# Moving one link of a scan step one step ahead: decay products, exponential and spreading in a Mamba-2 decoder layer

## The chip, the cores and the metric

The kernel runs on one core of a Trainium2 chip. The metric is the device time of one execution in microseconds (us); lower is better. The core has a matrix engine (TensorE, PE in the profile; its weight loads are PEld), VectorE (DVE), ScalarE (ACT), GpSimd (POOL) and a queue that issues transfers (SyncE, SP). Each engine runs its own list of instructions in order and waits for the others by semaphores.

## The reference

One decoder layer over 2 x 1024 tokens of 256 values: a Mamba-2 block with a gated MLP, then cross attention to 77 context tokens, then a second gated MLP with integer weights; each is added to its input and normalised. The change touches the state space scan of the first block alone:

```python
dt = softplus(dt + dt_bias); dA = exp(dt * -exp(A_log))
def step(h, inputs):                       # one token
    h = h * dA_t[:, :, None, None] + einsum('bh,bn,bhp->bhpn', dt_t, B_t, x_t)
    y = einsum('bhpn,bn->bhp', h, C_t)
y = y + D * x
y = rmsnorm(y * silu(z), ssm_norm_w) @ out_proj_w.T
```

There are 8 heads of 64 values and 128 states.

## The kernel before, in words

The kernel computes the scan in chunks of 128 tokens. There are 8 chunks for each of two batches, so 16 steps n, the batches in turn: step n = 2c + b treats chunk c of batch b. For each head, step n needs the 128 x 128 matrix exp(sum of the log decays between two tokens), times the masked products of C and B ("gram"). It is made in a row of four operations on four engines:

- POOL, `spread_decay(n)`: it copies the step's log decays (high and low part, L551) and spreads them by a select over 128 columns into `a_upper` (L553).
- PE, the decay products: four matmuls of 512 columns, `a_upper` against a triangle of ones, into two PSUM banks, `decay_psum` (in the profile L1382, psum<-parts,later_high).
- ACT, the exponential of these banks in place (L815).
- DVE, the masking: `decay = decay_psum * gram` (L1133).

With it PE makes the step's intra products (L1539, 8 heads, each in two passes). Beside them a step has the inter product, C against the state of the chunk before (psum<-work, x2, just after the cb copy), and for step n-1 the transposes of the gated values (L1499), the gain product that updates the state (psum<-work, x2 again) and the output projection (12 matmuls, psum<-wout_high or wout_low). L1382 is the line of a helper, so these products are told apart by their operands.

PE's order in step n is: decay products n, inter product n, transposes n-1, gain product n-1, intra products n, projection n-1. ACT's order is: the cb copy n (L813, B and C of the step's chunk into a small buffer), exponential n, and then `finish_step(n-1)`: the high half of the transposed gated values (L789), a square with its sum (L792) and, behind a wait for projection n-1, the mixed copy (L797), which drains it. The inter product n waits for the cb copy n. DVE's order in step n is: sum and gate of step n-1 (L1108, L1113), the weighted values (L1129), the masking n (L1133), the low half of the transposed gated values n-1 (L1101), and three updates (L1140, L1146, L1149). POOL's is: `spread_decay(n)`, the weighing for step n-1 (L563), the skip sum n-1 (L569) and the skip product n (L591).

`decay_psum`, `a_upper` and `decay` have one buffer each. `steps(engine, first, count, peeled, last)` runs over the chunks: the first is written out, the others are a hardware loop of two steps, and the last `last` chunks are written out again. There is no transfer in a step.

Of the kernel before, what the change touches and what calls it, by code (L numbers as in the profile page):

```python
# [24 lines left out]
TILES = TOKENS // P  # L25
CHUNKS = LENGTH // P
# [7 lines left out]
SSM_HEADS = 8  # L34
# [63 lines left out]
def steps(engine, first, count, peeled=1, last=0):  # L98


    yield from range(first, first + peeled)
    with engine.Fori(first + peeled, count - last) as i:
        yield i
    yield from range(count - last, count)


def need(engine, semaphore, count):

    if not isinstance(count, int) or count > 0:
        engine.wait_ge(semaphore, count)  # L110
# [11 lines left out]
def decoder_program(nc, d):  # L122
# [8 lines left out]
    with ctx:  # L131
# [175 lines left out]
        def bank(k, n=512):  # L307
            return psum[:, 512 * k:512 * k + n]
# [104 lines left out]
        def per_row(a, n):  # L413

            return a.unsqueeze(1).broadcast_to([P, n, a.shape[1]])

        def step_of(c, b):

            return BATCH * c + b, CHUNKS * b + c
# [56 lines left out]
        def _(pool):  # L476
# [70 lines left out]
            def spread_decay(n, tile):  # L547


                need(pool, decay_filled, n)  # L550
                nc.gpsimd.tensor_copy(a_step, log_parts[:, tile]).then_inc(a_copied, 1)  # L551
                wait_alone(pool, a_copied, n + 1)
                nc.gpsimd.affine_select(out=a_upper.rearrange("p a h t -> p (a h) t"),  # L553
                                        in_=per_head(a_step.rearrange("p a h -> p (a h)"), P), compare_op=ALU.is_ge,
                                        fill=0.0, base=0, pattern=[[0, 2 * SSM_HEADS], [1, P]], channel_multiplier=-1) \
                    .then_inc(a_upper_ready, 1)
# [16 lines left out]

            pool.wait_ge(conv_filled, CONV_TILES * BLOCKS)
            pool.wait_ge(z_filled, TILES)
            for c in steps(pool, 0, CHUNKS):
                for b in range(BATCH):
                    n, tile = step_of(c, b)
                    last = step_of(c, 0) if b else step_of(c - 1, BATCH - 1)
                    spread_decay(n, tile)  # L580
                    if isinstance(n, int) and n == 0:
                        pool.wait_ge(taps_done, PAIR_TAPS * PAIRED * BLOCKS)
                        pool.wait_ge(halo_done, 1 + PAIRED * (BLOCKS - 1))
                        pool.wait_ge(t_filled, 6 * BLOCKS)
                        nc.gpsimd.memset(state, 0.0).then_inc(state_zeroed, 1)
                        pool.wait_ge(t_drained, 5 * BLOCKS)
                    else:
                        weigh_state(n - 1, last[1])
                        add_skip(n - 1)
                        pool.wait_ge(y_skipped, n)  # L590
                    nc.gpsimd.tensor_tensor(xd, xtok[:, tile, :].rearrange("p (h e) -> p h e", h=SSM_HEADS), skip, ALU.mult) \  # L591
                        .then_inc(xd_ready, 1)

            first = slice(0, BLOCK_TILES)
            pool.wait_ge(gated_squared, step_of(BLOCK_TILES - 1, 0)[0] + 1)
# [78 lines left out]
        def _(act_e):  # L674
# [110 lines left out]
            def finish_step(n, tile, between=None):  # L785

                act_e.wait_ge(gatedT_filled, n + 1)
                need(act_e, mixed_filled, n)
                nc.scalar.copy(gatedT_high, bank(6).rearrange("p (k s) -> p k s", s=P)).then_inc(gatedT_ready, 1)  # L789
                act_e.wait_ge(gated_ready, n + 1)  # L790
                need(act_e, gated_squared, n)
                nc.scalar.activation(bank(2), gated, ACT.Square, accum_out=gated_ss[:, bass.ds(tile, 1)]) \  # L792
                    .then_inc(gated_squared, 1)
                if between:
                    between()
                act_e.wait_ge(mixed_filled, n + 1)
                nc.scalar.copy(mixed[:, tile, :], bank(7, DIM)).then_inc(mixed_drained, 1)  # L797
# [6 lines left out]
            act_e.wait_ge(taps_done, PAIR_TAPS * PAIRED * BLOCKS)  # L804
            act_e.wait_ge(halo_done, 1 + PAIRED * (BLOCKS - 1))
            act_e.wait_ge(t_filled, 6 * BLOCKS)
            for c in steps(act_e, 0, CHUNKS):
                for b in range(BATCH):
                    n, tile = step_of(c, b)
                    last = step_of(c, 0) if b else step_of(c - 1, BATCH - 1)  # L810

                    need(act_e, gain_filled, n - 1)
                    nc.scalar.copy(cb_step[:, b], cb[:, tile]).then_inc(cb_copied, 1)  # L813
                    act_e.wait_ge(decay_filled, n + 1)
                    nc.scalar.activation(decay_psum, decay_psum, ACT.Exp).then_inc(decay_ready, 1)  # L815
                    if not (isinstance(n, int) and n == 0):
                        finish_step(n - 1, last[1])

            def square_hs(i):

# [557 lines left out]
        def _(pe):  # L1378
# [127 lines left out]
                                              (wout_high[:, k, :], wout_low[:, k, :])) for k in range(INNER // P)]) \  # L1506
                    .then_inc(mixed_filled, 1)

            for c in steps(pe, 0, CHUNKS):
                for b in range(BATCH):  # L1510
                    n, tile = step_of(c, b)
                    first = isinstance(n, int) and n == 0

                    pe.wait_ge(a_upper_ready, n + 1)
                    need(pe, mask_ready, n)
                    for h in range(2):
                        heads = slice(h * SSM_HEADS // 2, (h + 1) * SSM_HEADS // 2)
                        last = product(bank(h), [(later_high, a_upper[:, part, heads, :]) for part in range(2)])
                    last.then_inc(decay_filled, 1)

                    pe.wait_ge(cb_copied, n + 1)
                    pe.wait_ge(state_zeroed, 1)
                    need(pe, state_ready, n - 1)
                    need(pe, y_decayed, n)
                    product(bank(3), [(cb_step[:, b, 0, :], state[:, b].rearrange("p h e -> p (h e)"))]) \
                        .then_inc(inter_filled, 1)
                    if not first:
                        transpose_gated(n - 1)

                        pe.wait_ge(xw_ready, n)  # L1530
                        need(pe, state_ready, n - 1)
                        product(bank(5), [(cb_step[:, 1 - b, 1, :], xw.rearrange("p h e -> p (h e)"))]) \
                            .then_inc(gain_filled, 1)

                    pe.wait_ge(mask_ready, n + 1)
                    pe.wait_ge(xdt_ready, n + 1)
                    need(pe, y_summed, n)
                    for h in range(SSM_HEADS):
                        last = nc.tensor.matmul(bank(4)[:, h * HEAD_DIM:(h + 1) * HEAD_DIM], decay[:, h, :], xdt[:, h, :],  # L1539
                                                start=True, stop=True)  # L1540
                    last.then_inc(intra_filled, 1)
                    if not first:
                        project_gated(n - 1)
            transpose_gated(TILES - 1)
# [286 lines left out]
```

## Time and profile before

| | us |
|---|---|
| median of 3 runs | 620.65 (618.7 to 623.22) |
| the profiled execution | 618.48 |
| its span, first to last instruction | 616.6 |
| mean granted clock of TensorE | 0.951 of full speed |
| busy: PE, DVE, ACT, POOL | 86%, 64%, 43%, 40% of the span |
| inter product of step 2 to that of step 15 | 136.36 to 225.95 |

Times in the rows are microseconds from the span's start. Busy times of PE are modelled, since its matmuls are pipelined: one matmul's end lies beyond the start of the next.

### The profile page before, as it was taken

The page shows a single profiled execution, that of the slowest core. Times are in us where ns is not written, and L with a number is a line of the kernel's source. Part 1 is how long each engine was busy: PE and PEld are TensorE (multiplying, and loading weights), DVE is VectorE, ACT ScalarE, POOL GpSimd, SP SyncE. Part 2 cuts the span into 40 slices and gives each one's busy share as a digit, 9 for nine tenths or more (in the row PEclk, how much of TensorE's full clock was granted, in tenths as well). Part 3 has the DMA queues.
Part 4 walks back from the last instruction along what each step waited for, and adds up shares of the span by engine and source line. Part 5 has one row for each costly group of instructions (what it writes and reads, how often), then busy time and mean ns, then how long its engine had stood idle before and what let it go on. Part 6 is the DMA issues. An engine that isn't in the chain of part 4 may idle for free.

```text
span 616.6 us, 9058 instructions
## 1 busy us (share of the span) xinstructions
PE 532.7 (86%) x3220; PEld 453.2 (73%) x3220; DVE 395.1 (64%) x689; ACT 268.0 (43%) x517; POOL 243.6 (40%) x204
## 2 busy tenths in 40 slices
PE   1879897389999995979799976689999989999994
PEld 1668786357776774868687765589999968988884
DVE  1689877779999999445452416477787645456252
ACT  4477677434344437524231412355655524132230
POOL 2091100399888975345442713000070005343241
PEclk9989999599999996989899987899999989999998
DMA  8300002000000006000000000000000000010011
GB/s 293 58 2 2 0 1 95 0 2 1 0 0 0 0 0 238 1 1 0 2 0 1 0 1 0 1 2 1 2 2 1 1 0 1 2 35 35 1 35 35
DMA packets 11197, 13.08 MB, mean 21 GB/s; under 512 B 5402, under 2 KB 9754, under 8 KB 10778
## 3 DMA queue, kind: packets, MB, share of 16 engines
q1 hardware_dynamic: 11162, 12.62, 6.3%
q8 instruction: 22, 0.36, 0.2%
q14 instruction: 13, 0.11, 0.1%
HBM read 10.35 MB, written 2.26 MB: 20 GB/s over the span
## 4 chain that ended last, share of the span: by engine, by line
PE 68%; DVE 14%; issue 5%; ACT 5%; POOL 5%; DMA 1%; SPq 0%; DVEq 0%; ACTq 0%; POOLq 0%
PE psum L1382 50%; PE psum L1666 5%; DVE work L1045 5%; PE psum L1539 4%; POOL act_low L624 3%; PE psum L1653 2%; DMA wide<-in_ctx 1%; PE psum L1408 1%; DVE work L1133 1%; PE psum L1421 1%; ACT psum L815 1%; POOL keys_low L646 1%; PE psum L1553 1%; DVE late L1289 1%; DVE hT_low L993 1%
## 5 line engine op out<-in xcount | busy, mean ns | idle before, releaser
L624 POOL TENSOR_TENSOR act_low<-late,act_high 128x512 fp32r<-128x512 f32 (+1 forms) x48 | 69.3, 1447 | 41.2 <-ACT act_high L860 41.2
L852 ACT ACTIVATE late<-psum 128x512 f32<-128x512 f32 (+1 forms) x48 | 28.6, 597 | 124.4 <-PE psum L1382 124.4
L1219 DVE TENSOR_TENSOR late<-late,psum 128x512 f32<-128x512 f32 x44 | 30.0, 685 | 47.2 <-PE psum L1382 39.9
L1193 DVE TENSOR_TENSOR late<-psum,stream 128x256 f32<-128x256 f32 x32 | 13.4, 425 | 71.6 <-PE psum L1382 64.9
L1045 DVE SCALAR_TENSOR_TENSOR work<-work,vec 128x512 f32<-128x512 f32 x72 | 53.6, 814 | 0.0
L487 POOL TENSOR_SCALAR block_in_rstd<-cross_mean_var 128x4 f32<-128x4 f32 x4 | 0.8, 193 | 116.6 <-DVE cross_mean_var L1327 116.5
L1539 PEld LDWEIGHTS psum<-work 128*128 128x128 f32 x256 | 29.9, 192 | 14.2 <-DVE work L1133 14.2
L1382 PE MATMUL psum<-hT_high,ffn_gu_high 128*128 128x512 f32 x96 | 38.5, 401 | 0.5 <-DVE stream L1317 0.5
L1382 PE MATMUL psum<-mlp_down_high,act_high 128*128 128x256 f32 x96 | 31.6, 329 | 8.1 <-POOL act_low L624 8.1
L1382 PE MATMUL psum<-hT_high,ffn_gu_low 128*128 128x512 f32 x96 | 38.2, 398 | 0.0
L1382 PE MATMUL psum<-hT_low,ffn_gu_high 128*128 128x512 f32 x96 | 38.1, 397 | 0.0
L487 POOL TENSOR_SCALAR block_rstd<-block_mean_var 128x4 f32<-128x4 f32 x8 | 1.5, 192 | 92.5 <-DVE block_mean_var L1202 92.5
L1666 PEld LDWEIGHTS psum<-values,probT 128*128 128x128 f32 (+1 forms) x320 | 37.4, 192 | 0.8 <-ACT probT L922 0.8
L1666 PE MATMUL psum<-values,probT 128*128 128x51 f32 (+2 forms) x320 | 37.2, 273 | 0.5 <-ACT probT L922 0.5
L1382 PE MATMUL psum<-hT_high,mlp_gu_high 128*128 128x512 f32 x88 | 36.4, 414 | 1.4 <-DVE hT_low L993 1.4
L929 ACT ACTIVATE prob<-prob 128x616 f32<-128x616 f32 x32 | 23.0, 719 | 32.6 <-DVE prob L1293 32.6
L553 POOL TENSOR_SCALAR_AFFINE_SELECT parts<-work 128x2048 fp32r<-128x2048 f32 x16 | 36.2, 2265 | 2.1
L1382 PE MATMUL psum<-hT_low,mlp_gu_high 128*128 128x512 f32 x88 | 35.5, 404 | 0.0
L1382 PE MATMUL psum<-hT_high,mlp_gu_low 128*128 128x512 f32 x88 | 35.4, 402 | 0.0
L1382 PE MATMUL psum<-work 128*128 128x512 f32 x62 | 33.1, 615 | 2.3 <-ACT work L813 2.2
L1289 DVE TENSOR_REDUCE late<-psum 128x8 f32<-128x616 f32 x32 | 25.4, 793 | 14.7 <-PE psum L1382 14.7
L1539 PE MATMUL psum<-work 128*128 128x64 f32 x256 | 31.4, 276 | 2.6 <-DVE work L1133 1.7
(211 smaller groups left out, 1642.5 us busy)
## 6 DMA issues: line engine op xcount, KB each, us to landing
stream<-in_x SPq DMA_DIRECT2D x4, 512.0 KB, 10.0
out<-late SPq DMA_DIRECT2D x4, 512.0 KB, 2.9
ffn_gu<-in_ffn_gu SPq DMA_DIRECT2D x1, 1536.0 KB, 8.5
mlp_gu<-in_mlp_gu SPq DMA_DIRECT2D x1, 1408.0 KB, 6.1
wide<-in_win SPq DMA_DIRECT2D x1, 1288.0 KB, 8.6
mlp_down<-in_mlp_down SPq DMA_DIRECT2D x1, 768.0 KB, 4.4
ffn_down<-in_ffn_down SPq DMA_DIRECT2D x1, 768.0 KB, 9.9
wide<-in_wout SPq DMA_DIRECT2D x1, 512.0 KB, 8.8
```

Of the source, the lines that this page charges most:

```text
L553: nc.gpsimd.affine_select(out=a_upper.rearrange("p a h t -> p (a h) t"), in_=per_head(a_step.rearrange("p a h -> p (a h)"), P), compare_op ...
L624: nc.gpsimd.tensor_tensor(act_low[0:rows, m, :], act[0:rows, m % 2, :], act_high[0:rows, m, :].bitcast(f32), ALU.subtract).then_inc(p.act_ ...
L852: nc.scalar.activation(silu_gate[0:rows, m % 2, :], bank(2 + 2 * (m % 2))[0:rows], ACT.Silu) \
L929: nc.scalar.activation(prob[:, n % 2, heads, :], prob[:, n % 2, heads, :], ACT.Exp, scale=float(HD) ** -0.5) \
L1045: nc.vector.scalar_tensor_tensor(conv[:, m + u, :], raw[:, m + u, k:k + BLOCK], conv_w[:, conv_place[m + u], k:k + 1], conv[:, m + u, :], ...
L1193: nc.vector.tensor_tensor(summed[:, t, :], bank(down_bank(p, i, t), DIM), stream[:, BLOCK_TILES * i + t, :], ALU.add).then_inc(p.summed, 1)
L1219: nc.vector.tensor_tensor(act[:, m % 2, :], silu_gate[:, m % 2, :], bank(3 + 2 * (m % 2)), ALU.mult) \
L1289: nc.vector.tensor_reduce(top, scores, AX.X, ALU.max).then_inc(max_ready, 1)
L1382: last = nc.tensor.matmul(out, lhsT, rhs, start=k == 0, stop=k == len(pairs) - 1)
L1539: last = nc.tensor.matmul(bank(4)[:, h * HEAD_DIM:(h + 1) * HEAD_DIM], decay[:, h, :], xdt[:, h, :], start=True, stop=True)
L1653: last = nc.tensor.transpose(bank(4 + f % 2)[0:rows, k * P:(k + 1) * P], flat[:, begin:begin + rows], ident)
L1666: last = nc.tensor.matmul(bank(6)[:, at:at + count * VW], probT[0:rows, j, :], values[b][0:rows, j, 0:count, :].rearrange("p h e -> p (h e)"),
```

## The change

The four operations lose their common place at the head of a step. The decay products of step n+1 are issued in step n, between intra products n and projection n-1. The exponential n+1 goes between the square and the mixed copy of `finish_step(n-1)`, in step 0 behind the cb copy. `spread_decay(n+1)` goes to the end of step n on POOL. Those of step 0 stand ahead of the loops. The last chunk is written out on these three engines, since the last step has no step after it. DVE's list is unchanged.

```diff
+        def next_tile(c, b):
+            return step_of(c, 1)[1] if b == 0 else step_of(c + 1, 0)[1]
...
+            spread_decay(0, 0)
+            for c in steps(pool, 0, CHUNKS, last=1):
...
-                    spread_decay(n, tile)
...
                     nc.gpsimd.tensor_tensor(xd, ...).then_inc(xd_ready, 1)
+                    if not last_step(n):
+                        spread_decay(n + 1, next_tile(c, b))
...
+            def exponential(n):
+                act_e.wait_ge(decay_filled, n + 1)
+                nc.scalar.activation(decay_psum, decay_psum, ACT.Exp).then_inc(decay_ready, 1)
+            exponential(0)
+            for c in steps(act_e, 0, CHUNKS, last=1):
...
                     nc.scalar.copy(cb_step[:, b], cb[:, tile]).then_inc(cb_copied, 1)
-                    act_e.wait_ge(decay_filled, n + 1)
-                    nc.scalar.activation(decay_psum, decay_psum, ACT.Exp).then_inc(decay_ready, 1)
-                    if not (isinstance(n, int) and n == 0):
+                    if isinstance(n, int) and n == 0:
+                        exponential(1)
+                    elif last_step(n):
                         finish_step(n - 1, last[1])
+                    else:
+                        finish_step(n - 1, last[1], lambda: exponential(n + 1))
...
+            def fill_decay(n):
+                pe.wait_ge(a_upper_ready, n + 1)
+                need(pe, mask_ready, n)
+                for h in range(2):
+                    heads = slice(h * SSM_HEADS // 2, (h + 1) * SSM_HEADS // 2)
+                    last = product(bank(h), [(later_high, a_upper[:, part, heads, :]) for part in range(2)])
+                last.then_inc(decay_filled, 1)
+            fill_decay(0)
+            for c in steps(pe, 0, CHUNKS, last=1):
...
-                    pe.wait_ge(a_upper_ready, n + 1)
-                    need(pe, mask_ready, n)
-                    for h in range(2):
...
                     last.then_inc(intra_filled, 1)
+                    if not last_step(n):
+                        fill_decay(n + 1)
                     if not first:
                         project_gated(n - 1)
```

## Rows read from the trace of the kernel before

**Rows 1.** Busy times by step: stretch, length, then PE, PEld, DVE, ACT, POOL, PEclk.
```profile
178.25:184.70 6.45, 6.45 (x40) 4.93 (x40) 6.03 (x9) 2.54 (x6) 5.96 (x5) 1.00 0.00 0
184.70:192.01 7.31, 6.79 (x41) 4.92 (x41) 6.81 (x9) 3.27 (x7) 6.31 (x6) 1.00 0.00 0
sum 13.76, PE 13.24 PEld 9.86 DVE 12.84 ACT 5.82 POOL 12.28; mean PE 6.62 PEld 4.93 DVE 6.42 ACT 2.91 POOL 6.14
```
**Rows 2.** Chain of waits, steps 9 and 10: start, us, what.
```profile
184.81 1.02 ACT psum L815
...
187.26 2.00 PE psum L1539 x16
...
191.32 0.41 ACT work L813
```
**Rows 3.** Timeline, steps 8 to 10: start, us, engine, line, operation, [idle before].
```profile
183.56 0.28 PE L1382 MATMUL psum<-wout_high,gatedT_low 128*128 128x256 f32 x1
...
184.24 0.41 ACT L813 COPY work<-wide 128x256 f32 x1
...
184.70 1.12 PE L1382 MATMUL psum<-work 128*128 128x512 f32 x2
...
185.41 2.27 POOL L553 TENSOR_SCALAR_AFFINE_SELECT parts<-work 128x2048 fp32r<-128x2048 f32 x1
...
187.12 0.68 DVE L1101 TENSOR_TENSOR gatedT_low<-psum,gatedT_high 128x512 fp32r<-128x512 f32 x1
...
189.07 0.36 PE L1382 MATMUL psum<-wout_high,gatedT_high 128*128 128x256 f32 x1
...
190.41 0.28 PE L1382 MATMUL psum<-wout_high,gatedT_low 128*128 128x256 f32 x1
...
190.52 1.11 PE L1382 MATMUL psum<-parts,later_high 128*128 128x512 f32 x4
...
192.01 1.10 PE L1382 MATMUL psum<-work 128*128 128x512 f32 x2 [0.38 <-ACT work L813]
...
197.33 0.28 PE L1382 MATMUL psum<-wout_high,gatedT_low 128*128 128x256 f32 x1
```
**Rows 4.** Waits in the scan: who waited for whom, us in all, times, longest.
```profile
ACT mixed L797 <- PE psum L1382: 44.3, 14, 3.4
```
**Rows 5.** Timeline, steps 0 and 1, and the inter products of steps 2 and 15.
```profile
121.71 1.76 PE L1382 MATMUL psum<-parts,later_high 128*128 128x512 f32 x4
...
123.50 1.01 ACT L815 ACTIVATE psum<-psum 128x1024 f32<-128x1024 f32 x1
...
125.82 2.00 PE L1539 MATMUL psum<-work 128*128 128x64 f32 x16 [1.15 <-DVE work L1133]
...
127.63 1.19 PE L1382 MATMUL psum<-parts,later_high 128*128 128x512 f32 x4
...
128.66 1.02 PE L1382 MATMUL psum<-work 128*128 128x512 f32 x2
...
130.23 0.66 PE L1499 MATMUL psum<-con,work 128*128 128x128 f32 x4 [0.55 <-DVE work L1113]
...
130.72 1.02 PE L1382 MATMUL psum<-work 128*128 128x512 f32 x2
...
131.97 2.00 PE L1539 MATMUL psum<-work 128*128 128x64 f32 x16 [0.22 <-DVE work L1133]
...
136.36 1.10 PE L1382 MATMUL psum<-work 128*128 128x512 f32 x2
...
225.95 1.13 PE L1382 MATMUL psum<-work 128*128 128x512 f32 x2
```
**Rows 6.** Busy times and clock behind the scan and in the attention; columns as above.
```profile
232.00:234.00 2.00, 0.00 (x0) 0.00 (x0) 1.93 (x5) 1.72 (x7) 0.00 (x0) 1.00 0.00 0
...
236.00:238.00 2.00, 0.85 (x4) 0.85 (x5) 1.59 (x3) 2.00 (x5) 1.73 (x3) 0.50 0.92 337
...
396.00:398.00 2.00, 0.28 (x2) 0.03 (x1) 1.15 (x2) 1.66 (x2) 0.00 (x0) 1.00 0.00 0
```

More of the change, by code:

```diff
@@ L415, in per_row, with last_step @@
             return a.unsqueeze(1).broadcast_to([P, n, a.shape[1]])
+        def last_step(n):
+            return isinstance(n, int) and n == TILES - 1
+        def next_tile(c, b):
+            return step_of(c, 1)[1] if b == 0 else step_of(c + 1, 0)[1]
         def step_of(c, b):
@@ L575, in _ @@
             pool.wait_ge(z_filled, TILES)
-            for c in steps(pool, 0, CHUNKS):
+            spread_decay(0, 0)
+            for c in steps(pool, 0, CHUNKS, last=1):
                 for b in range(BATCH):
@@ L806, in _ @@
             act_e.wait_ge(t_filled, 6 * BLOCKS)
-            for c in steps(act_e, 0, CHUNKS):
+            def exponential(n):
[3 more added lines that the diff above has]
+            for c in steps(act_e, 0, CHUNKS, last=1):
                 for b in range(BATCH):
@@ L1507, in project_gated @@
                     .then_inc(mixed_filled, 1)
-            for c in steps(pe, 0, CHUNKS):
+            def fill_decay(n):
[7 more added lines that the diff above has]
+            for c in steps(pe, 0, CHUNKS, last=1):
                 for b in range(BATCH):
@@ L1512, in _ @@
                     first = isinstance(n, int) and n == 0
-                    pe.wait_ge(a_upper_ready, n + 1)
-                    need(pe, mask_ready, n)
-                    for h in range(2):
-                        heads = slice(h * SSM_HEADS // 2, (h + 1) * SSM_HEADS // 2)
-                        last = product(bank(h), [(later_high, a_upper[:, part, heads, :]) for part in range(2)])
-                    last.then_inc(decay_filled, 1)
                     pe.wait_ge(cb_copied, n + 1)
```

## The prediction

> **What bounds the kernel now.** I read the busy shares of the whole span first; they cover stages with different limits and say nothing yet about the scan. Then its stretches, cut at the starts of two neighbouring steps: step 8 (178.25 to 184.70) takes 6.45 us and step 9 (184.70 to 192.01) 7.31, a pair 13.76. In step 8 PE is busy throughout, in step 9 for 6.79 us; VectorE is busy 12.84 us of the pair and GpSimd 12.28, so nothing but PE is full [rows 1]. The chain of waits in this stretch is PE work, except at two places of each pair: once the way exponential, masking, intra products (ScalarE L815, VectorE L1133, PE L1539), and once ScalarE's mixed copy, its cb copy, the inter product [rows 2]. The change aims at the first. The second decides, so I measured both on the timeline [rows 3].
>
> Place one, in odd steps. The exponential of step 9 starts at 184.81, when the decay products have ended, the masking follows it, and the intra products wait for the masking until 187.26, behind inter product, transposes and gain product, which PE makes meanwhile. From the inter product's start to the end of the output projection (the last projecting matmul's start + 0.28) step 9 takes 190.69 - 184.70 = 5.99 us and step 10 takes 197.61 - 192.01 = 5.60. So the exponential on the path costs 0.39 us in every odd step; in an even one I count nothing.
>
> Place two, in every step. The mixed copy of step n-1 waits for the projection, the last PE work of step n; the cb copy of step n+1 stands behind it in ScalarE's order; and the inter product of step n+1 waits for that copy. From the projection's end to the next inter product it is 184.70 - 183.84 = 0.86 us into odd steps (cb copy 184.24 to 184.65, inter product at once) and 192.01 - 190.69 = 1.32 into even ones, where the loop jumps back. I call this the tail. Today PE makes the next decay products in it: four matmuls, that end 0.94 us after the projection (190.52 + 1.11 against 190.69). They fill the short tail and leave 0.38 us idle in the long one, which the row of the inter product puts down to the cb copy. ScalarE, meanwhile, waited 44.3 us in 14 times for the projection, with the cb copy behind the wait [rows 4].
>
> **The change part by part.** *Spreading on GpSimd.* Written out, GpSimd's own order is the same before and after (copy and select of step n+1 after the skip product of step n); only the loop's boundary moves. It costs nothing while GpSimd is in time: the select for step 10 ran 185.41 to 187.68, and the decay products will want it when the intra products of step 9 end, about 189.05: 1.4 us to spare. If that cover went, the decay products and everything behind them would wait by the difference. GpSimd is busy 6.14 us a step [rows 1], so a longer step leaves it more room. Two more unrolled steps on three engines: between nothing and the 0.46 us by which the tail with the loop's jump is longer than the one without; I take nothing.
>
> *Exponential one step ahead.* On ScalarE it moves from behind the cb copy to ahead of the mixed copy, whose wait is what is queued behind it. It takes 1.01 us, and starts when the decay products end, while the projection then still takes 190.69 - 189.07 = 1.62: it hides with half a microsecond to spare. Masking now finds its input long ready, so the 0.39 us of the odd steps go. What is late next is VectorE's list, busy 6.42 us a step [rows 1], of the 7.63 that come out below.
>
> *Decay products ahead of the projection.* This is the price. They leave the tail, which stays as long as it is, since ScalarE's copies make it, and they enter the stretch from inter product to projection, where PE has no wait for them to fill: the projection's input, the low half, was ready at 187.12 + 0.68 = 187.80, 1.27 us before the first projecting matmul. Each step so gets longer by their whole 0.94 us; behind intra products they once ended 1.00 us after them (127.63 + 1.19 against 125.82 + 2.00) [rows 5], so 0.94 to 1.00. I take 0.94, from the row in the steady state.
>
> The steps become: even (tail into an odd one) 5.60 + 0.94 + 0.86 = 7.40, odd 5.60 + 0.94 + 1.32 = 7.86, a pair 15.26 instead of 13.76. From the inter product of step 2 to that of step 15 it is now 225.95 - 136.36 = 89.59 us [rows 5]; after it is 7 x 7.40 + 6 x 7.86 = 98.96: **+9.4**.
>
> *First steps.* ScalarE now does the exponential of step 0 ahead of its cb copy, and that of step 1 ahead of the cb copy of step 1, with no projection to hide it. By the rows of the start [rows 5], the inter product of step 0 comes at 124.95 and the intra products at 126.05; decay products to 128.85, exponential to 129.9, cb copy to 130.2, inter product of step 1 at 130.25, where it was 128.66. Of that only part is lost, since PE today waits for the gated values until 130.23: now the transposes follow the inter product at 131.27, the gain product 0.49 us later and the intra products 1.0 after that, at 132.75 for 131.97, 0.78 late; with the decay products of step 2, 0.94 more, the inter product of step 2 is **1.7** late. Ends: 0.8, if VectorE's late values hide the rest, to 2.0.
>
> *Last step.* It loses its masking wait: **-0.4**; nothing is added.
>
> Sum: 9.4 + 1.7 - 0.4 = 10.7 us. Bounds: if 0.23 us of the long tail (PE's start after the copy, 192.01 against 191.73, less the 0.05 it takes elsewhere) are its own jump and get hidden now, six times, 1.4 less; with 1.00 for the products and 0.05 more to wake PE after an idle, 13 x 0.11 = 1.4 more; the first steps take 0.9 off or add 0.3. So 8.4 to 12.4. The profiled execution took 618.48 us (span 616.6 and 1.9 around it) and becomes 629.2; the median of the runs is 2.2 higher, 620.65, and by it the time is 631.3. I forecast 631.
>
> **The rivals.** *Faster: the exponential is what binds.* The chain's way from exponential to intra products (184.81 to 187.26) leaves the path, and the decay products find cover in their new place. That gain is at most what PE loses there, 0.39 in eight odd steps, 3.1 us: 617.5. It decides only if the projection would otherwise have waited for the low half by 0.94 us or more after the intra products; the rows show it ready 1.27 us early. 4%.
>
> *Within 1%: half of the products stay hidden*, because the tail shrinks when PE waits in it for longer, or because VectorE's long updates run elsewhere and quicken the gating. All of the jump's 0.46 us in six even steps and a start without loss would leave 10.7 - 2.8 - 1.7 = 6.2 us, 626.9, just at the edge. 8%.
>
> *Far slower: the clock falls.* PE now idles about 1.1 us in each step. Behind the scan PE has no matmul from 232 to 234 us, at a clock of 1.00 (2.4 GHz), and from 236 on it stands at 0.50 (1.2 GHz) [rows 6]. The four decay products of step 0, made while the clock came up, took 1.76 us, against 1.11 [rows 3, 5]: by that ratio a step's 6.54 us of PE work would grow by 3.8 and 13 steps by 50 us, to 681. Against it: in a stretch of the attention PE was busy 0.28 us of 2.00, at 1.00 [rows 6]. 3%. The Trainium skill (TensorE: Matmul & The Clock Gate, A second HAM failure mode: psum-queue depth-cycling) tells of a kernel in which short idle times between groups of matmuls made the clock swing between its two levels; that rule speaks against this change, and the stretch at 1.00 with an idle PE speaks against it here.
>
> *Slower by more: ScalarE or GpSimd falls behind*, the mixed copy waiting for the exponential or the products for the select. The room is 0.5 and 1.4 us; each 0.2 us beyond costs 13 x 0.2 = 2.6, some 634 to 638. 7%.
>
> **How the numbers follow.** The forecast (8.4 to 12.4 us more) has 78%, and the rivals 4, 8, 3 and 7. The runs of before lie from 618.7 to 623.2, so a median may stand two microseconds off: I take 625.5 to 636, which leaves out the faster case, the clock and the edges of the others. One per cent, 6.2 us, is about what this measurement tells from no change. Slower by more than that: 78 + 3 + 7 and a little of the edge, 0.87; within it 0.11, the faster case with the rest of its chance among it; faster 0.02, where that case meets a tail without its jump (3.1 + 2.8 = 5.9 us).
>
> **What would show it.** Right: the stretch from inter product to projection at about 6.5 us in every step; PE idle 0.9 and 1.3 us before the inter products, released by the cb copy; no wait of L1539 for the masking; pairs of 15.3 us; the clock at 1.00 throughout; all stages after the scan as before, shifted. Wrong: decay products that wait for the select, a mixed copy behind the exponential, or a tail under 0.8 us. The forecast fails as a whole if the cb copy doesn't release the inter product.

## The result, and the profile after

| | before | after |
|---|---|---|
| median, us | 621.93 (618.7 to 623.22, 4 runs) | 638.75 (635.08 to 639.76, 4 runs) |
| ratio, 95% interval | | 1.0268 [1.0206, 1.033] |
| the profiled execution, its span | 618.48, 616.6 | 639.69, 638.0 |
| mean granted clock of the profiled execution | 0.951 | 0.934 |
| inter product of step 2 to that of step 15 | 89.59 | 102.89 |

The kernel became slower by 16.8 us. The forecast was 10.7 more, so the direction was right; the forecast time, 631, lies 7.8 us below the median, and the median lies outside the stated range of 625.5 to 636. The two profiled executions differ by more than the medians do (21.4 us of span), because that of before lies 3.4 us under its median and that of after 0.9 over. Where runs of a kernel lay over 1.5% above its fastest one and at a lower clock, as two of the first experiment's four did, its ratio leaves them out.

The busy times of two neighbouring steps after, cut at their inter products (stretch, length, then PE, PEld, DVE, ACT, POOL, PEclk), answer to [rows 1]:

```profile
189.85:198.00 8.15, 6.80 (x40) 5.05 (x40) 8.01 (x10) 2.89 (x6) 5.92 (x6) 1.00 0.00 0
198.00:205.78 7.78, 6.49 (x41) 5.16 (x41) 6.21 (x8) 2.99 (x6) 6.53 (x6) 1.00 0.00 0
sum 15.93, PE 13.29 PEld 10.21 DVE 14.21 ACT 5.88 POOL 12.45; mean PE 6.65 PEld 5.11 DVE 7.11 ACT 2.94 POOL 6.23
```

The odd step (the second) takes 7.78 us for a forecast of 7.86. The even one takes 8.15 for 7.40, and in it VectorE is busy for 8.01 us, where the two steps of before had 6.03 and 6.81 [rows 1]. Its list of instructions is the same. Two rows of the chain of waits after (start, us, what) replace [rows 2]:

```profile
189.06 2.49 DVE work L1147
...
197.54 0.42 ACT work L829
```

ScalarE's cb copy (L829 now) is still on it. The exponential is not; a VectorE instruction that the forecast did not cost at all, the weighted values (L1147; L1129 before), stands in its place. The timeline of the same stretch (start, us, engine, line, operation, [idle before]) answers to [rows 3]:

```profile
188.37 0.19 POOL L559 COPY work<-hs 128x16 f32 x1
188.45 0.69 DVE L1131 TENSOR_TENSOR work<-work,wide 128x512 f32<-128x512 f32 x1 [0.34 <-DVE work L1126]
188.70 2.31 POOL L561 TENSOR_SCALAR_AFFINE_SELECT parts<-work 128x2048 fp32r<-128x2048 f32 x1
189.06 2.49 DVE L1147 TENSOR_TENSOR work<-wide,dt 128x512 f32 x1
189.85 1.10 PE L1400 MATMUL psum<-work 128*128 128x512 f32 x2 [1.28 <-ACT work L829]
192.74 2.00 PE L1559 MATMUL psum<-work 128*128 128x64 f32 x16 [0.49 <-DVE work L1151]
194.55 1.18 PE L1400 MATMUL psum<-parts,later_high 128*128 128x512 f32 x4
196.53 0.71 DVE L1131 TENSOR_TENSOR work<-work,wide 128x512 f32<-128x512 f32 x1
196.64 0.66 POOL L559 COPY work<-hs 128x16 f32 x1
197.17 0.68 DVE L1147 TENSOR_TENSOR work<-wide,dt 128x512 f32 x1
197.44 2.27 POOL L561 TENSOR_SCALAR_AFFINE_SELECT parts<-work 128x2048 fp32r<-128x2048 f32 x1
198.00 1.12 PE L1400 MATMUL psum<-work 128*128 128x512 f32 x2 [0.86 <-ACT work L829]
```

Two things are to be seen. PE stands idle 1.28 us before the even step's inter product and 0.86 before the odd one's, released by the cb copy: the tail, as forecast (1.32 and 0.86). And the weighted values take 2.49 us where GpSimd's select has started 0.36 us ahead of them, and 0.68 where they start 0.27 ahead of it. Where they are long they end 0.54 us after the select does (191.55 against 191.01), masking starts late, at 191.48, and the intra products wait 0.49 for it. One view over all sixteen shows that this is new for this line: its rows, before and then after (count, shortest, median and longest in ns).

```profile
L1129 DVE TENSOR_TENSOR work<-wide,dt x16: 677/682/691, 121.5 to 226.4; 128x512 f32 x14, 128x512 f32<-128x512 f32 x2
```

```profile
L1147 DVE TENSOR_TENSOR work<-wide,dt x16: 676/685/2490, 122.1 to 244.9; 128x512 f32 x14, 128x512 f32<-128x512 f32 x2
```

The long ones are six, all in even steps (4, 6, ... 14). I call this the hold-up. Why does it strike here now? In the waits of before (who waited for whom, us in all, times, longest) GpSimd's copy ahead of the select stood behind the decay products in 13 of the 16 steps, and after in two only:

```profile
POOL work L551 <- PE psum L1382: 4.5, 13, 0.5
```

```profile
POOL work L559 <- PE psum L1400: 1.8, 2, 1.1
```

That wait, some 0.35 us long (4.5 / 13), kept the select just behind the weighted values. With the decay products made a step ahead it is gone, and which of the two starts first goes with a tenth of a microsecond: at 188.37 the copy comes 0.08 us ahead of the gate (L1131) and takes 0.19; at 196.64 it comes 0.11 behind it and takes 0.66, which puts the select behind the weighted values.

The waits of the scan after (same columns) answer to [rows 4]:

```profile
ACT psum L820 <- PE psum L1400: 45.5, 16, 5.8
...
PE psum L1400 <- ACT work L829: 17.1, 16, 1.5
...
PEld psum L1559 <- DVE work L1151: 8.9, 7, 1.7
...
ACT mixed L807 <- PE psum L1400: 6.5, 14, 0.5
```

ScalarE's long wait is now the exponential's, and the mixed copy behind it waits 0.5 us at most: there was room for the exponential. The start after, with the inter products of steps 0, 1, 2 and 15, answers to [rows 5]:

```profile
125.81 1.12 PE L1400 MATMUL psum<-work 128*128 128x512 f32 x2 [1.49 <-ACT work L829]
...
132.94 2.07 PE L1400 MATMUL psum<-work 128*128 128x512 f32 x2 [1.41 <-ACT work L829]
...
142.78 1.10 PE L1400 MATMUL psum<-work 128*128 128x512 f32 x2 [0.96 <-ACT work L829]
...
245.67 1.12 PE L1400 MATMUL psum<-work 128*128 128x512 f32 x2 [0.77 <-ACT work L829]
```

The same two matmuls take 1.12, 2.07 and 1.10 us: the clock fell here. Busy times and granted clock of three stretches of the start (columns as in the first view), beside [rows 6]:

```profile
126.00:128.00 2.00, 2.00 (x11) 1.35 (x11) 1.73 (x3) 0.00 (x0) 1.94 (x3) 0.89 0.00 0
...
134.00:136.00 2.00, 2.00 (x7) 1.37 (x6) 0.00 (x0) 0.10 (x1) 0.00 (x0) 0.50 0.00 0
...
138.00:140.00 2.00, 2.00 (x17) 1.92 (x16) 1.39 (x2) 0.00 (x0) 2.00 (x2) 1.00 0.02 4
```

The clock falls between 127 and 128 us, behind the first of PE's two waits for the cb copy. The second, ahead of 132.94, comes when it stands at 0.50 (1.2 GHz) already; at 138 it is back at 1.00 (2.4 GHz).

So the span grew by 21.4: 0.6 ahead of the scan, 5.8 to the inter product of step 2 (142.78 - 136.36 - 0.59), 13.3 from there to that of step 15, and 1.7 in the last step and all behind it.

### The profile page after: what moved, and what is told of

It reads as the page before. It is cut to its first block, busy times and chain, and to the rows that moved or that the text cites. A ratio compares the mean times of both kernels' runs of the same rounds, so it can differ in the third digit from the quotient of the medians.

```text
span 638.0 us, 9047 instructions
## 1 busy us (share of the span) xinstructions
PE 539.8 (85%) x3220; PEld 462.5 (72%) x3220; DVE 403.3 (63%) x689; ACT 268.6 (42%) x517; POOL 244.5 (38%) x204
## 4 chain that ended last, share of the span: by engine, by line
PE 68%; DVE 15%; issue 5%; ACT 5%; POOL 3%; DMA 1%; DVEq 1%; SPq 0%; POOLq 0%; ACTq 0%
PE psum L1400 51%; PE psum L1688 5%; PE psum L1559 3%; DVE work L1063 3%; POOL act_low L634 3%; DVE work L1147 2%; PE psum L1675 2%; PE psum L1439 2%; DMA wide<-in_ctx 1%; PE psum L1426 1%; DVE work L1151 1%; DVE work L1167 1%; POOL keys_low L656 1%; PE psum L1517 1%; DVE work L1126 1%
## 5 line engine op out<-in xcount | busy, mean ns | idle before, releaser
L1063 DVE SCALAR_TENSOR_TENSOR work<-work,vec 128x512 f32<-128x512 f32 x72 | 55.8, 843 | 0.0
L1400 PE MATMUL psum<-work 128*128 128x512 f32 x62 | 35.0, 648 | 17.1 <-ACT work L829 17.1
L1559 PEld LDWEIGHTS psum<-work 128*128 128x128 f32 x256 | 31.8, 198 | 13.8 <-DVE work L1151 8.9
L1400 PE MATMUL psum<-mlp_down_high,act_high 128*128 128x256 f32 x96 | 33.8, 352 | 8.1 <-POOL act_low L634 8.1
L820 ACT ACTIVATE psum<-psum 128x1024 f32<-128x1024 f32 x16 | 16.1, 1008 | 45.5 <-PE psum L1400 45.5
```

The source lines that it names most:

```text
L1063: nc.vector.scalar_tensor_tensor(conv[:, m + u, :], raw[:, m + u, k:k + BLOCK], conv_w[:, conv_place[m + u], k:k + 1], conv[:, m + u, :], ...
L1400: last = nc.tensor.matmul(out, lhsT, rhs, start=k == 0, stop=k == len(pairs) - 1)
```

## The experiments

Three theories went into them. **A, the tail**: the inter product waits for the cb copy, the copy stands behind the mixed copy, and the decay products are no longer there to fill that time; the price is 0.94 us a step. **B, the hold-up**: GpSimd's select, freed of its wait, starts ahead of VectorE's weighted values, which then take 2.49 us; about 0.7 us in each of six even steps. **C, the start**: with the exponentials of steps 0 and 1 ahead of the first two cb copies PE waits 1.49 and 1.41 us, and the clock falls behind the first of these waits. Each kernel is compared with runs of before on the same chip; "scan" is the time from the inter product of step 2 to that of step 15 in its profiled execution (before 89.59, after 102.89).

**The cb copy ahead (A).** In after, cb copy n+1 goes ahead of exponential n+1.

```diff
+            def copy_cb(n, b, tile):
+                need(act_e, gain_filled, n - 1)
+                nc.scalar.copy(cb_step[:, b], cb[:, tile]).then_inc(cb_copied, 1)
+            def ahead(n, b, tile):
+                copy_cb(n, b, tile)
+                exponential(n)
+            ahead(0, 0, 0)
...
-                    nc.scalar.copy(cb_step[:, b], cb[:, tile]).then_inc(cb_copied, 1)
...
-                        finish_step(n - 1, last[1], lambda: exponential(n + 1))
+                        finish_step(n - 1, last[1], lambda: ahead(n + 1, 1 - b, next_tile(c, b)))
...
```

> The changed kernel, but the cb copy of step n+1 stands ahead of the exponential of step n+1 on ScalarE, so no longer behind the wait for the projection; that of step 0 ahead of the exponential of step 0. Theory A (the tail: decay products left the cover of ScalarE's mixed copy and cb copy, and the inter product waits for these): the inter product follows the projection without a wait, a step from inter product to inter product is 6.5 to 6.9 us instead of 7.4 to 8.1, inter product of step 2 to that of step 15 is 85 to 90 us instead of 102.9, and the time is 615 to 622. Rival B (VectorE and GpSimd with their shared stretches set the length of the step): steps stay at 7.4 or more, 630 or more. Rival C (the clock at the start is most of it): steps as in the changed kernel, only the first steps quicker, 633 to 635.

Measured: ratio 1.0110 [1.0035, 1.0185], 632.78 us as the median of all four runs (626.76 to 640.03). The ratio stands on the runs of 626.76 and 629.37; the profiled one took 636.18. The expected 615 to 622 did not come. The busy times of two steps in that execution, and then its timeline in the first of them, show why:

```profile
171.69:180.22 8.53, 6.56 (x43) 4.99 (x41) 8.39 (x9) 2.88 (x6) 6.30 (x6) 1.00 0.00 0
180.22:186.51 6.29, 6.29 (x42) 5.01 (x41) 6.02 (x8) 2.88 (x6) 5.97 (x5) 1.00 0.00 0
```

```profile
171.69 1.02 PE L1408 MATMUL psum<-work 128*128 128x512 f32 x2
...
171.93 2.31 POOL L561 TENSOR_SCALAR_AFFINE_SELECT parts<-work 128x2048 fp32r<-128x2048 f32 x1
...
172.30 2.49 DVE L1155 TENSOR_TENSOR work<-wide,dt 128x512 f32 x1
...
175.98 1.22 PE L1567 MATMUL psum<-work 128*128 128x64 f32 x9 [1.97 <-DVE work L1159]
```

No inter product waits for a copy any more, and the step without a hold-up takes 6.29 us with PE full: A is right. In the seven even steps from 2 to 14 the weighted values take 2.49 us and the intra products wait 1.97 to 2.02. Two of these steps take 8.5 and 8.6 us. In the other five the clock falls behind that wait (0.55 from 192 to 194 us, for one), and they take 10.1 to 10.3. So the scan is 105.7 in this execution: the hold-up and the clock together take more than A gives back. By the ratio, 1.0110 against 1.0268 for after, over half of what the change cost is won back; how often the clock falls in the two runs behind this ratio no trace shows.

**The select waits for the weighted values (B).** In after, one wait more on GpSimd.

```diff
                 need(pool, decay_filled, n)
+                need(pool, xdt_ready, n)
```

> The changed kernel with one wait more: GpSimd's copy and select for step n+1 wait until VectorE has made the weighted values of step n (L1147), so that the two no longer run at once. Theory B (in six even steps that VectorE operation starts just behind the select and is held up by it, 2.49 us instead of 0.68, which makes the masking and the intra products late): all weighted values take 0.68 us, even steps 7.4 us instead of 8.1, 4 to 5 us less in all: 633 to 635. If the 2.49 us were no hold-up by the select, or lay off the path: 638 as the changed kernel, or more by the new wait.

Measured: 634.11 us (631.84 to 636.22), ratio 1.0208 [1.0144, 1.0272], inside what B expected. From its timeline, VectorE's and GpSimd's rows in an even step:

```profile
186.16 0.68 DVE L1148 TENSOR_TENSOR work<-wide,dt 128x512 f32 x1
...
187.07 0.20 POOL L560 COPY work<-hs 128x16 f32 x1 [1.39 <-DVE work L1148]
187.41 2.01 POOL L562 TENSOR_SCALAR_AFFINE_SELECT parts<-work 128x2048 fp32r<-128x2048 f32 x1
```

All sixteen weighted values are short, and the select takes 2.01 us when no VectorE instruction with two inputs in SBUF runs beside it. Even steps take 7.33 to 7.38, odd ones 7.8 to 8.1 (the last two 7.6), the scan 99.35: the forecast's 98.96, but for a GpSimd that now works late.

**The order of the start (C).** In after, the first two cb copies go ahead of exponentials 0 and 1.

```diff
+            copy_cb(0, 0, 0)
             exponential(0)
+            copy_cb(1, 1, next_tile(0, 0))
...
-                    nc.scalar.copy(cb_step[:, b], cb[:, tile]).then_inc(cb_copied, 1)
+                    if not (isinstance(n, int) and n < 2):
+                        copy_cb(n, b, tile)
```

> The changed kernel with its first two cb copies put back ahead of the exponentials of steps 0 and 1; all other steps as in the changed kernel. Theory C (PE's two waits of 1.4 us for these copies let the clock fall to 0.50 just behind the start of the scan): the clock stays at 1.00 from about 124 us on and the inter product of step 2 comes 3.5 to 5 us sooner, 634 to 635. If the clock at the start is chance and not these waits: 0.8 us sooner at the same clock, 637 to 638, or a low clock here as well.

Measured: 633.69 us (631.76 to 637.04), ratio 1.0219 [1.0153, 1.0284]. The clock holds 1.00 at the start, the inter product of step 2 comes at 137.31, and the scan is unchanged at 102.92. The number is as C expected; the cause is not shown by it, because two kernels that keep the waits of the start (the one above, and after with the swap below) hold the clock as well.

**Before with the cb copy ahead.** The same move in before, whose tail also leaves PE idle for 0.38 us in every other step.

```diff
-                    nc.scalar.copy(cb_step[:, b], cb[:, tile]).then_inc(cb_copied, 1)
...
-                        finish_step(n - 1, last[1])
+                        finish_step(n - 1, last[1], lambda: copy_cb(n + 1, 1 - b, following))
...
```

> The kernel before with the cb copy of step n+1 alone moved, between the square and the mixed copy; decay products, exponential and spreading where they were. Theory A: the 0.38 us that PE waits for it into even steps go, and with them up to 0.4 us a pair; odd steps keep their wait for the masking, which may grow by what the inter product comes sooner: 617 to 621, at most 0.5% less. A rival by which ScalarE's order doesn't matter: no difference at all.

Measured: 623.41 us (620.69 to 627.15), ratio 1.0043 [1.001, 1.0077]; 617 to 621 had been expected. The tail's 0.38 us are gone and the steps are even, 7.03 to 7.12 (the last two 6.9), but their sum is longer (scan 91.63). Its timeline shows the other side of the hold-up:

```profile
183.56 1.83 POOL L569 TENSOR_TENSOR work<-work 128x512 f32<-128x512 f32 x1
183.57 0.68 DVE L1158 TENSOR_TENSOR work<-work 128x512 f32<-128x512 f32 x1
...
185.50 0.69 DVE L1117 TENSOR_TENSOR work<-psum,work 128x512 f32<-128x512 f32 x1 [1.25 <-POOL work L569]
```

Here GpSimd is the one held: its skip sum takes 1.83 us, against 1.28 in before, while VectorE's third update runs, and VectorE's sum waits 1.25 for it.

**Both, with different ways to keep the select back.** After with the cb copy ahead, and then: a swap on VectorE (weighted values between sum and gate instead of behind the gate) with the select waiting for the weighted values (the fifth kernel); the select waiting for the gate, without the swap (the sixth, the last line of the diff); the swap alone, without a wait (the seventh). The eighth is after once more.

```diff
-                dve.wait_ge(y_summed, n + 1)
+                if between:
+                    between()
+                dve.wait_ge(y_summed, n + 1)
...
-                        gate_step(n - 1, last[1])
...
-                    nc.vector.tensor_tensor(xdt, ...).then_inc(xdt_ready, 1)
+                        gate_step(n - 1, last[1], weigh_values)
...
+                need(pool, gated_ready, n - 1)
```

> The changed kernel with three edits: the cb copy of the next step ahead of the exponential (as in the first experiment); VectorE makes the weighted values between the sum and the gate instead of behind the gate; GpSimd's copy and select wait for the weighted values of the step before. Theory A with B: neither the tail nor a hold-up is left, what binds is GpSimd's round (copy, select, weighing, skip sum, then VectorE's sum and weighted values, 6.6 us by the rows); no weighted values over 0.8 us; inter product of step 2 to that of step 15 is 85 to 89 us, the time 614 to 621. If one of the two theories is wrong, steps of 7.4 us or more and 628 or more.

> The changed kernel with the cb copy of the next step ahead of the exponential, and GpSimd's copy and select waiting for the gate of the step before; VectorE's order as in the changed kernel, so that its weighted values start just ahead of the select. Theory B: whichever of the two starts first runs at its own pace and the other is held up, so the weighted values take 0.68 us and the select 2.0 to 2.4; the round is 6.8 to 7.0 us a step, the time 617 to 623. If the hold-up is not a matter of who starts first, some weighted values still take 2 us or more, 626 or more.

> As the first of this call, without the wait on GpSimd: only VectorE's order keeps the two-input operations clear of the select. Theory B: now the gate comes nearest to the select; where it starts behind it, it takes 2 us or more and the time is 622 to 632, where it always starts ahead, 614 to 620.

> The changed kernel once more, beside the others: 635 to 640. Theory C (the clock): where its clock at the start of the scan stays at 1.00, the span is about 4 us shorter than where it falls to 0.50; its six weighted values of 2.49 us are there in any case.

| | us | ratio to before | scan | steps |
|---|---|---|---|---|
| swap and wait | 624.52 (622.21 to 627.67) | 1.0048 [1.0022, 1.0075] | 94.19 | 7.04 to 7.07, 7.48 |
| wait for the gate | 626.6 (623.93 to 632.86) | 1.0087 [1.005, 1.0124] | 95.01 | 7.23 to 7.37 |
| swap alone | 618.26 (616.91 to 622.25) | 0.9972 [0.9945, 0.9999] | 87.55 | 6.66 to 6.78 |
| after again | 636.43 (635.06 to 638.46) | 1.0235 [1.0196, 1.0273] | 102.97 | 7.4 to 8.4 |

The two with a wait missed what was expected of them. The hold-up of the weighted values is gone (at most 1.16 us, and 0.69), but a select put late by a semaphore makes GpSimd's list the next to be late: with the wait for the gate the copy waits 0.8 us in each of 13 steps, and the skip sum behind it meets VectorE's update. The groups by GpSimd line (count, then busy us and mean ns), steps from 150 to 220 us, of before and then of that kernel:

```profile
L569 POOL TENSOR_TENSOR work<-work 128x512 f32<-128x512 f32 x10 | 12.8, 1277 | 0.0
```

```profile
L578 POOL TENSOR_TENSOR work<-work 128x512 f32<-128x512 f32 x10 | 17.4, 1740 | 0.0
```

Of these the swap alone is not slower than before; its interval, 0.9945 to 0.9999, just excludes no difference. The busy times of one step, and its timeline at one inter product:

```profile
183.96:190.74 6.78, 6.48 (x43) 5.00 (x42) 6.55 (x9) 2.88 (x6) 6.46 (x6) 1.00 0.00 0
```

```profile
190.41 0.93 DVE L1156 TENSOR_TENSOR work<-wide,dt 128x512 f32 x1
...
190.74 0.66 POOL L559 COPY work<-hs 128x16 f32 x1
...
191.26 0.68 DVE L1141 TENSOR_TENSOR work<-work,wide 128x512 f32<-128x512 f32 x1
191.54 2.27 POOL L561 TENSOR_SCALAR_AFFINE_SELECT parts<-work 128x2048 fp32r<-128x2048 f32 x1
...
191.87 1.21 DVE L1165 TENSOR_TENSOR work<-psum,wide 128x1024 f32<-128x1024 f32 x1
```

The copy meets the weighted values (0.66 and 0.93 us), the gate starts 0.28 us ahead of the select, and the next VectorE work beside the select is the masking, which keeps its 1.21 us. After again gave the same six instructions of 2.49 us and a scan 0.08 longer, so the hold-up is no accident of one execution; its clock fell at the start as well.

**The swap by itself.** Is the one step ahead needed at all, and what does the swap do without the cb copy? Before with copy and swap (the ninth), before with the swap (the tenth), after with the swap (the eleventh); the edits are those above.

> The kernel before with the two edits that made the changed kernel quick: the cb copy of the next step ahead of the mixed copy, and VectorE's weighted values between the sum and the gate. Decay products, exponential and spreading stay at the head of their own step. If these two edits are all and the one step ahead is worth nothing: steps of 6.7 to 6.8 us and 617 to 619, as with all three. If the step ahead is needed to take exponential and masking off the way to the intra products once the tail is gone: PE waits for the masking in every step, 6.85 to 7.1 us a step, 620 to 624.

> The kernel before with VectorE's weighted values between the sum and the gate, nothing else. No operation was held up by the select before, so there is nothing to win by order; the gate comes 0.6 us later and with it the transposes: 6.9 us a step, 620 to 623. A gain of more than 2 us would mean that the swap shortens VectorE's round by itself.

> The changed kernel with the swap on VectorE alone, the cb copy where the change left it. Theory B by another way than a wait: no weighted values of 2.49 us, even steps 7.4 us instead of 8.1, inter product of step 2 to that of step 15 about 99 us as forecast, 632 to 636. Theory A: the tail stays, so it cannot come below 630.

| | us | ratio to before | scan | steps |
|---|---|---|---|---|
| before, copy and swap | 622.77 (620.71 to 623.68) | 1.0041 [1.0012, 1.007] | 89.44 | 6.86 to 6.89 |
| before, swap | 618.82 (617.35 to 622.58) | 0.9991 [0.9952, 1.003] | 89.29 | 6.4 to 6.5, 7.3 to 7.4 |
| after, swap | 631.32 (628.5 to 632.11) | 1.0176 [1.0143, 1.0209] | 97.94 | 7.32 to 7.39, 7.81 to 7.87 |

Before with the swap missed what was expected of it, 6.9 us a step and 620 to 623: the swap changes nothing there. After with the swap, just under its expected 632, is the kernel that the forecast described: no hold-up, and the tail as it was. Its steps:

```profile
185.50:192.82 7.32, 6.46 (x40) 5.09 (x41) 5.99 (x8) 2.89 (x6) 5.91 (x6) 1.00 0.00 0
192.82:200.66 7.84, 6.56 (x41) 5.20 (x41) 7.00 (x10) 2.99 (x6) 6.99 (x6) 1.00 0.00 0
```

The forecast had 7.40 and 7.86. The seventh kernel differs from this one by the cb copy's place alone, and its scan is 10.4 us shorter: that is the tail's price. Before with copy and swap shows what the one step ahead is worth: the weights of its intra products (PEld) still wait in every step for the masking, 0.8 us of it on average,

```profile
PEld psum L1554 <- DVE work L1148: 10.5, 13, 0.9
```

and it stays at 6.88 us a step, where the seventh kernel waits 0.4 there and has 6.7.

**The select in two halves.** If the weighted values are held for as long as the select runs, two selects of half the size hold them half as long.

```diff
+                for part in range(2):
+                    half = nc.gpsimd.affine_select(out=a_upper[:, part], in_=per_head(a_step[:, part], P), ...,
+                                                   pattern=[[0, SSM_HEADS], [1, P]], channel_multiplier=-1)
...
```

> The changed kernel with the select of 128x2048 made as two selects of 128x1024, one behind the other; nothing else moved. Theory B, held up to the end of the select that is running: two selects of 1.0 to 1.2 us, the six weighted values take 1.2 to 1.6 us instead of 2.49, even steps 7.4 to 7.6 us instead of 8.1, and the time is 632 to 637. If VectorE is held up as long as GpSimd has selects in its queue, or merely runs slower beside them: 2.5 us as before and 636 to 639.

Measured: 633.39 us (630.19 to 637.25), ratio 1.0195 [1.0151, 1.024], inside what B expected. From its timeline, VectorE's and GpSimd's rows:

```profile
187.79 2.89 POOL L562 TENSOR_SCALAR_AFFINE_SELECT parts<-work 128x1024 fp32r<-128x1024 f32 x2
...
188.16 1.58 DVE L1148 TENSOR_TENSOR work<-wide,dt 128x512 f32 x1
```

The weighted values now take 1.58 us, six times as before, which their place in VectorE's list can bear: even steps are 7.32 to 7.40 (the last 7.48) and the scan is 98.26. The instruction ends at 189.74, 0.94 us before the pair of selects does: it is held by the one that runs, not by both.

## Why the prediction was right in direction and wrong in size

The medians differ by 16.8 us, for 10.7 forecast. The profiled pair gives 21.4, of which about 4.5 are the clock's fall in this one execution (below); what is left, 16.9, divides into the steps 13.3, the start some 1.3, the rest 2.3.

**Decay products ahead of the projection, +9.4 forecast: right where nothing else came in.** The tail stayed (0.86 and 1.28 us), released by the cb copy, and the products' whole 0.94 us went into the step: 7.78 for 7.86 in odd steps, and 7.32 and 7.84 for 7.40 and 7.86 once the hold-up is taken out by the swap. The three kernels without a full hold-up have scans of 97.94, 98.26 and 99.35 around the forecast's 98.96; the cb copy moved out of the tail removes the wait.

**Exponential one step ahead: this term failed.** The text had masking "find its input long ready" and VectorE's list next in line, busy 6.42 of 7.63 us. The exponential was ready, and VectorE was next in line; but its busy time was carried over from before as if it could not change, and priced at nothing. In six even steps it grew by 1.81 us (2.49 for 0.68), which VectorE's slack did not hold: they take 8.09 to 8.45 us instead of 7.40, 4.65 us together. The other steps came out 0.72 under the forecast, and what is left, 3.9, is the scan's 13.3 against 9.4. With the swap, which takes the hold-up away, the scan is 4.95 shorter, and the ratio to before, 1.0176 of 619.97, is 10.9 us for the 10.7 forecast. So close a hit is in part luck, since the scan alone is 1.0 under the forecast there.

**Spreading on GpSimd: right on lateness, wrong on the price of nothing.** The select was in time: it ended at 191.01, and the decay products that read it began at 194.55. What was missed is that the change takes a wait away from GpSimd. I asked what would happen if the select came too late; it came too early, and what it ran beside was not asked. The trace of before could have told. GpSimd's copy waited in 13 of its steps, and a hold-up of the same kind stood in it already, on VectorE's third update (start, us, engine, line, operation):

```profile
181.94 1.28 POOL L569 TENSOR_TENSOR work<-work 128x512 f32<-128x512 f32 x1
```

```profile
182.24 1.53 DVE L1149 TENSOR_TENSOR work<-work 128x512 f32<-128x512 f32 x1
```

The update takes 0.68 us at its shortest and 1.53 at the median of sixteen. Here GpSimd's skip sum started 0.30 us ahead of it, and it ends 0.55 after the skip sum does, as the weighted values of after end 0.54 after the select. So some 0.85 us of VectorE's 6.42 a step were such waiting before the change, and only the place was new.

**Two more unrolled steps, nothing forecast.** Step 13, whose successor is now written out, took 7.38 us instead of some 7.8: about the 0.46 us that the text had as the other end, once.

**First steps, +1.7 forecast.** In the two profiled executions that keep this order at a full clock (the waiting select, and after with the swap) the inter product of step 2 comes 16.1 to 16.2 us after the first weighted values, against 14.8 in before: 1.3. In the profiled execution of after it is 20.7, so the fall costs about 4.5. Whether the new order makes it likelier stays open: with the same waits the clock fell in three profiled executions (after twice, and the split select) and held 1.00 in those two; it fell as well with the copies ahead, where PE waited 1.36 us for masking instead. And the runs of before spread in the same way, 617.73 us at a mean clock of 0.951 and 622.74 at 0.935, so a spread of this size is not after's alone. Of after's four runs two had a mean clock of 0.934, and two of 0.950 and 0.953, at 637.81 and 635.08 us; how much of the difference of the medians is the clock's stays open.

**Last step, -0.4 forecast.** It and all behind it came out 1.7 longer in the profiled pair, and the part ahead of the scan 0.6. In all the profiled executions of these kernels the time from the inter product of step 15 to the end is 389.8 to 394.8 us, so 1.7 is within what it varies, and what the last step alone gained or lost is not shown.

**Of the rivals**, none came. The median lies next to the 634 to 638 of the rival with a late ScalarE or GpSimd, but its waits did not come: the mixed copy waited 0.5 us at most, and the select was in time. The clock did not swing in the steady scan of after: PE idles 0.86 and 1.28 us in turn at a clock of 1.00. With the cb copy ahead, where PE idled about 2 us in every other step, it fell in five of seven. Of the signs named, the tail, its releaser and the stretch from inter product to projection in odd steps (6.50 us) were right; pairs of 15.3 us (15.93), no wait of the intra products for the masking (seven waits, 8.9 us) and a clock of 1.00 throughout (0.50 at the start) were wrong.

**What the hold-up is.** Shown: a VectorE instruction with two inputs in SBUF takes 2.49 us when GpSimd's select has started first; 1.58 when the select is cut in two; 0.68 when it starts ahead of it. GpSimd's skip sum takes 1.83 instead of 1.28 when VectorE's third update starts with it, and the update then 0.68, and its copy 0.66 instead of 0.19 behind the gate. Masking, one of whose two inputs is in PSUM, keeps its 1.21 beside a select. The Trainium skill (SBUF — State Buffer, SBUF: two separate sides) says that VectorE and GpSimd share a pair of ports under an exclusive lock, that a VectorE instruction with two SBUF inputs contends for it with a GpSimd instruction that reads SBUF, and that whichever starts first keeps it for its whole instruction. The trace agrees, with these numbers. What the lock is made of no run here shows.

## What to carry to other kernels

Where two engines get in each other's way, a wait that looks harmless may be what keeps them apart: before moving the work it waits for, ask what that engine will start earlier, and beside what. A row's duration is a price only in the company it had; when the start order of two such engines changes by a tenth of a microsecond, an instruction can cost 0.68 or 2.49 us. One shape with two durations in the trace of before is a sign that such company is there already. And a move pays only with its companions: one step ahead alone cost 2.7%, the cb copy alone 0.4%, the swap alone nothing that could be measured, the three together gained 0.3%, which is hardly more than can be told from nothing (0.9972 [0.9945, 0.9999]).

## What the runs showed of the hardware

The waiting of an engine held this way stands in no column of idle time: it is inside the held instruction's own duration, so VectorE's busy time rose from 12.84 to 14.21 us a pair with the same 18 instructions. And the order, once reached, repeats: from step 4 to step 14 of after GpSimd's copy starts 0.08 us ahead of VectorE's gate in every even step and 0.11 behind it in every odd one, and with it the even steps take 8.1 us or more and most odd ones 7.8.
